# Four-batch Mamba block and routed experts: VectorE's small items put between dBu and the scans, positions laid out anew, the turned dBu path from the second batch on

## What was changed

On VectorE an item of the agenda no longer stands right behind the scans of its own step: it waits until the next plain step, and runs there between the multiplications (`inject`) and the scans; the gating of the batch before (`tail_yz`) stands there too. The first batch has no turned steps any more (26 turned steps become 20), and what prepares them (the transposed B and dtu) is made from the second batch on. Moments and norm of batch 1 run ahead of the loop; fronts, tails and expert weights have new positions; the scatters go 2 to a step instead of 4; waits and counts for the transposed dtu and B follow, since they start one batch later; and TensorE turns the second half of dBu after the step's other items where VectorE has items in the two steps before.

```diff
--- before.py
+++ after.py
@@ -42,11 +42,11 @@
     PADL = K - 1
 
 
-    EXPERTS = 1
+    EXPERTS = 0, 6, 7, 7, 9, 9, 10, 10, 11, 11, 12, 12, 13, 14, 15, 16
     RING = 3
     STAGES = 4
     PAIR = 2
-    SCATTERS = 4
+    SCATTERS = 2
     LOADED = 3
     FREE = 47
     LAG = 2
...
@@ -263,22 +263,17 @@
 
             return (psF[0], psF[0]) if b < B - 1 else (psX[0], psX[1])
 
-        FRONT = (("front_moments", 0), ("front_root", 0), ("front_norm", 1), ("front_turn", 2), ("front_conv0", 3),
-                 ("front_conv1", 4), ("front_conv2", 5), ("front_conv3", 6), ("front_silu", 7), ("front_z", 7),
-                 ("front_xproj", 8), ("front_uD", 8), ("front_low", 9), ("front_bc", 10), ("front_dt", 10),
-                 ("front_parts", 10), ("front_abs", 11), ("front_exp", 12), ("front_rounding", 13), ("front_sub", 13),
-                 ("front_log", 13), ("front_add", 13), ("front_dtu", 14), ("front_res", 15))
-
-        def front_at(b, name, at):
-
-            if b > 1:
-                return NS * (b - 1) + at - 2
-            return NS * (b - 1) + (at - 2 if at >= 6 else 3 if at == 4 else 4 if at == 5 else at)
-
-        TAIL = (("tail_turn0", 0), ("tail_turn1", 1), ("tail_proj", 2), ("tail_moments", 3), ("tail_root", 4),
-                ("tail_norm", 5), ("tail_xeT", 6), ("tail_base", 7), ("tail_aff", 7), ("tail_choose", 8),
-                ("tail_gate", 9), ("tail_rank", 9), ("tail_place", 10), ("tail_hot", 11), ("tail_sigm", 11),
-                ("tail_bias", 12), ("tail_b2", 13))
+        FRONT = (("front_moments", -3), ("front_root", -2), ("front_norm", -1), ("front_turn", 0), ("front_conv0", 1),
+                 ("front_conv1", 2), ("front_conv2", 3), ("front_conv3", 4), ("front_silu", 5), ("front_z", 5),
+                 ("front_xproj", 6), ("front_uD", 6), ("front_low", 7), ("front_bc", 8), ("front_dt", 9),
+                 ("front_parts", 8), ("front_abs", 9), ("front_exp", 10), ("front_rounding", 11), ("front_res", 11),
+                 ("front_log", 11), ("front_sub", 12), ("front_add", 12), ("front_dtu", 13), ("turn_B", 14),
+                 ("turn_dtu", 15))
+
+        TAIL = (("tail_turn0", 0), ("tail_turn1", 1), ("tail_proj", 2), ("tail_moments", 2), ("tail_root", 3),
+                ("tail_norm", 4), ("tail_xeT", 5), ("tail_base", 5), ("tail_aff", 6), ("tail_choose", 6),
+                ("tail_gate", 7), ("tail_rank", 7), ("tail_sigm", 8), ("tail_place", 8), ("tail_hot", 9),
+                ("tail_bias", 10), ("tail_b2", 11))
         TAIL_LAST = (("tail_turn0", 0), ("tail_turn1", 0), ("tail_proj", 1), ("tail_moments", 1), ("tail_root", 2),
                      ("tail_norm", 2), ("tail_xeT", 3), ("tail_aff", 4), ("tail_choose", 4), ("tail_gate", 4), ("tail_sigm", 4),
                      ("tail_rank", 5), ("tail_place", 5), ("tail_base", 5), ("tail_hot", 6), ("tail_bias", 7),
...
@@ -287,7 +282,8 @@
         agenda = [[] for _ in range(LAST + 1)]
         for b in range(1, B):
             for name, at in FRONT:
-                agenda[front_at(b, name, at)].append((name, b))
+                if b > 1 or at >= 0:
+                    agenda[NS * (b - 1) + at].append((name, b))
         routed = []
         for b in range(B):
             begin = NS * (b + 1) + (3 if b < B - 1 else 1)
...
@@ -302,17 +298,14 @@
                             for i, rows_ in enumerate(blocks):
                                 agenda[begin + at + i // pace].append(("scatter", rows_))
                             routed.append(begin + at + (len(blocks) - 1) // pace)
-        for b in range(B):
-            agenda[max(NS * b - 3, 0)].append(("turn_B", b))
-            agenda[max(NS * b - 2, 1)].append(("turn_dtu", b))
-        for k in range(2 * E):
-            agenda[EXPERTS + k].append(("turn_expert", k))
+        for k, at in enumerate(EXPERTS):
+            agenda[at].append(("turn_expert", k))
         agenda[1].append(("load_x", 2))
         agenda[NS + 1].append(("load_x", 3))
         for q in range(RING, B * NS // PAIR):
             agenda[PAIR * (q - RING) + 3].append(("load_C", q))
         for b in range(1, B):
-            agenda[front_at(b, "front_bc", dict(FRONT)["front_bc"])].insert(0, ("store_C", b))
+            agenda[NS * (b - 1) + dict(FRONT)["front_bc"]].insert(0, ("store_C", b))
 
 
 
...
@@ -366,7 +359,7 @@
 
         def by_token(n):
 
-            return (n % NS % 2 == 1 and n % NS >= (5 if n < NS else 3) and n < B * NS - 1)
+            return n > NS and n % NS >= 3 and n % 2 == 1 and n < B * NS - 1
 
         TURNED = [n for n in range(B * NS) if by_token(n)]
 
...
@@ -387,6 +380,13 @@
             if by_token(n):
                 return psX[lead[n]] if c else psB
             return psX[lead[n] ^ c]
+
+        VECTOR_ITEMS = ("tail_moments", "tail_norm", "tail_choose", "tail_place", "route", "front_moments", "front_norm",
+                        "front_low", "front_rounding")
+
+        def vector_items_in(n):
+
+            return any(name in VECTOR_ITEMS for k in (n - 2, n - 1) for name, _ in agenda[k])
 
         def steps(n, have):
 
...
@@ -548,8 +548,10 @@
             def front_turn(b):
                 if b == 0:
                     pe.wait_ge(S["win_ok"], 1)
+                elif b == 1:
+                    pe.wait_ge(S["rv_ok"], 2)
                 else:
-                    pe.wait_ge(S["dtuT_ok"], NC * b)
+                    pe.wait_ge(S["dtuT_ok"], NC * (b - 1))
                 pe.wait_ge(S["xh_ok"], b + 1)
                 for j in range(TB):
                     t = pe.transpose(psU[:, j * P:(j + 1) * P], xh[:, j, :], ident[:, :])
...
@@ -620,8 +622,7 @@
 
             def turn_B(b):
 
-                if b:
-                    pe.wait_ge(S["rv_ok"], 2 * b + 2)
+                pe.wait_ge(S["rv_ok"], 2 * b + 2)
                 pe.wait_ge(S["bc_ok"], b + 1)
                 for j in range(TB):
                     t = pe.transpose(psF[1][:, j * NS:(j + 1) * NS], bc[0:NS, j * P:(j + 1) * P], ident[0:NS, 0:NS])
...
@@ -630,9 +631,7 @@
             def turn_dtu(b):
 
                 pe.wait_ge(S["dtu_ok"], b + 1)
-                pe.wait_ge(S["BT_ok"], b + 1)
-                if b == 0:
-                    pe.wait_ge(S["rv_ok"], 2)
+                pe.wait_ge(S["BT_ok"], b)
                 for c in range(NC):
                     for j in range(TB):
                         t = pe.transpose((psF[1], psU)[c][:, j * P:(j + 1) * P], dtu[b % 2][:, c, j * P:(j + 1) * P],
...
@@ -812,14 +811,16 @@
                     spread_B(n + 1)
                 if LAG <= n < B * NS:
                     sum_state(n - LAG)
-                if by_token(n + 1):
-                    turn_dBu(n + 1, 1)
-                elif n + 1 < B * NS and by_token(n):
+                if n + 1 < B * NS and by_token(n):
                     spread_B(n + 1)
                 if n == B * NS:
                     for i in range(n - LAG, n):
                         sum_state(i)
+                if by_token(n + 1) and not vector_items_in(n):
+                    turn_dBu(n + 1, 1)
                 steps(n, have)
+                if by_token(n + 1) and vector_items_in(n):
+                    turn_dBu(n + 1, 1)
 
 
         @block.scalar
...
@@ -965,25 +967,25 @@
                        .then_inc(S["dA_ok"], 1)
 
             def turn_B(b):
-                act.wait_ge(S["BT_mm"], b + 1)
-                if b >= 2:
+                act.wait_ge(S["BT_mm"], b)
+                if b > 2:
                     act.wait_ge(S["dBuT_ok"], turned_before((b - 1) * NS))
                 act.activation(BT[b % 2][:, :, :].rearrange("p j s -> p (j s)"), psF[1][:, 0:TB * NS], ACT.Copy)\
                    .then_inc(S["BT_ok"], 1)
 
             def turn_dtu(b):
-                if b:
+                if b > 1:
                     act.wait_ge(S["dBuT_ok"], turned_before(b * NS))
                 for c in range(NC):
-                    act.wait_ge(S["dtuT_mm"], NC * b + c + 1)
+                    act.wait_ge(S["dtuT_mm"], NC * (b - 1) + c + 1)
                     act.activation(dtuT[:, c, :, :].rearrange("p j d -> p (j d)"), (psF[1], psU)[c][:, :], ACT.Copy)\
                        .then_inc(S["dtuT_ok"], 1)
 
             def weigh(n):
 
                 b, s = divmod(n, NS)
-                act.wait_ge(S["dtuT_ok"], NC * (b + 1))
-                act.wait_ge(S["BT_ok"], b + 1)
+                act.wait_ge(S["dtuT_ok"], NC * b)
+                act.wait_ge(S["BT_ok"], b)
                 act.wait_ge(S["turned_mm"], NC * turned_before(n))
                 for j in range(TB):
                     t = act.activation(dBuT[:, j, :, :], dtuT[:, :, j, :], ACT.Copy, scale=BT[b % 2][:, j, s:s + 1])
...
@@ -1060,7 +1062,9 @@
             weights_0()
             front_root(0)
             vectors()
+            front_res(0)
             front_hT(0)
+            front_root(1)
             front_silu(0)
             front_bc(0)
             front_abs(0)
...
@@ -1069,7 +1073,6 @@
             decay(0)
```

(41 more changed lines are left out.)

## The computation

```python
# selective scan, DI = 256 channels, NS = 16 states, per batch
h   = layernorm(x_norm) * gamma + beta
xin, z = split(h @ in_proj_w.T)
u   = silu(causal_depthwise_conv(xin, conv_w, 4 taps) + conv_b)
dt, Bm, Cm = split(u @ x_proj_w.T)
dt  = softplus(dt @ dt_proj_w.T + dt_b)
dA  = exp(dt * A[s]);  dBu = dt * u * Bm[s]
h_s[t] = dA[t] * h_s[t-1] + dBu[t]          # for each of 16 states
y   = (sum_s h_s * Cm[s] + u * D) * silu(z)
x1  = residual + y @ out_proj_w.T
# routed feed-forward, 8 experts, one expert for each token (argmax of x @ centroids)
out = x1n + gate * ffn_expert(layernorm(x1n))  # relu MLP 128 -> 512 -> 128, gated by a sigmoid
```

## Baseline

| what | value |
|---|---|
| median of 3 runs | 436.55 us (431.81 to 436.68) |
| profiled execution, its own time | 435.48 us |
| span of its trace | 433.5 us |
| busy: PE / VectorE / ScalarE / GpSimd | 310.6 / 301.0 / 284.8 / 225.0 us |
| mean granted TensorE clock | 0.841 of full speed |
| two scans on VectorE, lines L1238 (102 + 26) | 119.6 + 31.3 us |
| multiplications for dBu, L1227 (38 + 38) | 24.4 + 24.3 us |
| first scan starts, last scan starts | 41.3 us, 348.3 us |

### Profiler output for the unedited kernel

One profiled execution on the slowest core, in us unless ns is written; L12 is line 12 of the kernel. 1 busy time (PEld: TensorE's weight loads), 2 busy tenths in 40 slices (PEclk: granted clock), 3 DMA queues, 4 the chain that ended last, 5 costly groups with the idle time before them and its releaser, 6 DMA issues. The chain is left out here.

```text
span 433.5 us, 6638 instructions
## 1 busy us (share of the span) xinstructions
PE 310.6 (72%) x1940; PEld 256.8 (59%) x1940; DVE 301.0 (69%) x577; ACT 284.8 (66%) x632; POOL 225.0 (52%) x200
## 2 busy tenths in 40 slices
PE   3871397895658978675897770859988888967970
PEld 2430384674555746564575570748978888866870
DVE  5237984767897899999789999886799853312001
ACT  3259656879946795984479595427999646744760
POOL 5000374385955657694565668886455730171303
PEclk9995689869869985685998657758999999999995
DMA  7954211031222202111120210173432155255632
GB/s 208 349 153 145 73 51 48 2 101 49 57 65 72 76 22 80 48 48 48 57 91 8 93 49 6 38 257 111 170 123 99 69 170 168 81 157 174 208 116 56
DMA packets 36562, 43.31 MB, mean 100 GB/s; under 512 B 3034, under 2 KB 26051, under 8 KB 36528
## 3 DMA queue, kind: packets, MB, share of 16 engines
q1 hardware_dynamic: 34528, 40.33, 28.5%
q0 software_dynamic: 1200, 2.30, 1.8%
q10 hardware_dynamic: 800, 0.27, 0.2%
HBM read 25.99 MB, written 7.08 MB: 76 GB/s over the span
## 5 line engine op out<-in xcount | busy, mean ns | idle before, releaser
L1488 POOL TENSOR_TENSOR hC_room<-hs_room,Cb 128x512 f32<-128x512 f32 x127 | 158.6, 1272 | 121.3 <-DVE hs_room L1238 111.6
L1238 DVE TENSOR_TENSOR_SCAN hs_room<-dA,psX 128x512 f32<-128x512 f32 x102 | 119.6, 1202 | 9.6 <-PE psX L650 9.2
L657 PE MATMUL psY<-ident,hC_room 128*128 128x128 f32 x512 | 84.3, 320 | 0.0
L657 PEld LDWEIGHTS psY<-ident,hC_room 128*128 128x128 f32 x512 | 74.2, 169 | 9.0 <-issue 7.6
L650 PE MATMUL psB<-ident,dBuT 128*128 128x128 f32 x104 | 21.5, 343 | 37.8 <-ACT dBuT L989 22.4
L989 ACT ACTIVATE dBuT<-dtuT,BT 128x256 f32<-128x256 f32 x104 | 44.2, 502 | 5.2 <-PE psX L650 5.2
L618 PE MATMUL psB<-parts,pick 96*128 96x512 bf16 x38 | 16.8, 443 | 39.9 <-DVE psX L1227 34.0
L964 ACT ACTIVATE dA<-room,Aneg 128x512 f32<-128x512 f32 x64 | 42.4, 714 | 2.7 <-DVE hs_room L1238 2.5
L964 ACT ACTIVATE dA<-dt,Aneg 128x512 f32<-128x512 f32 x64 | 42.8, 727 | 1.7 <-DVE hs_room L1238 1.6
L650 PEld LDWEIGHTS psB<-ident,dBuT 128*128 128x128 f32 x104 | 14.9, 173 | 46.0 <-ACT dBuT L989 28.5
L786 PE MATMUL psF<-w_raw,hh 128*128 x296 | 40.6, 281 | 1.3 <-ACT room L1050 0.6
(11 more groups left out here) (248 smaller groups left out, 588.7 us busy)
## 6 DMA issues: line engine op xcount, KB each, us to landing
Cb<-c_rows SPq DMA_DIRECT2D x32, 512.0 KB, 3.7
w1s<-w_raw SPq DMA_DIRECT2D x37, 259.0 KB, 2.4
w_raw<-in_L_ffn_w_dram SPq DMA_DIRECT2D x16, 256.0 KB, 5.9
x_tiles<-xe SPq DMA_DIRECT2D x7, 256.0 KB, 4.2
room<-x_tiles SPq DMA_DIRECT2D x5, 256.0 KB, 3.4
y_tiles<-room SPq DMA_DIRECT2D x5, 256.0 KB, 3.1
xt<-in_L_attn_x_dram SPq DMA_DIRECT2D x4, 256.0 KB, 3.5
out_dram<-base SPq DMA_DIRECT2D x8, 128.0 KB, 1.9
```

The lines of the kernel that those rows point to most:

```text
L657: t = pe.matmul(psY[:, j, c * P:(c + 1) * P], src[:, c, j * P:(j + 1) * P], ident[:, :], start=first and j % 2 == 0 and c == 0, stop=True, ...
L1238: dve.tensor_tensor_scan(hs[n % AHEAD][:, c, :], dA[n % AHEAD][:, c, :], dBu_bank(n, c)[:, :], 0.0, ALU.mult, ALU.add).then_inc(S["h_ok"], 1)
L1488: pool.tensor_tensor(hC[n % AHEAD][:, c, :], hs[n % AHEAD][:, c, :], Cb[n // PAIR % RING][:, n % PAIR, :], ALU.mult).then_inc(S["hC_ok"], 1)
```

## A guess before measuring

VectorE was taken to set the pace from 41 to 349 us, with ScalarE, PE and GpSimd mostly following. From 436.5 us, 11 us (first batch) and 5 us (later batches) came off: 420 us, range 407 to 433.

## On the chip

Run time went down by 4.0%.

The kernel after takes 416.63 us (median of 4 runs, 415.61 to 418.1); the one before, with one more run beside it, 434.18 us (430.96 to 436.68). The ratio is 0.960, 95% interval 0.951 to 0.969: faster by 4%. The span of the trace fell from 433.5 to 416.4 us.

What follows compares the result with a forecast made beforehand.

Steps and rivals of the forecast that it cites:

- The sum: Whole kernel: 436.5 us less 11 us in the first batch and 5 us in the later ones, giving 420 us.
- The terms of the first batch: First batch's loop: 54.6 us of plain steps, 11.4 us of items, 4 to 5 us for expert weights; about 70.5 us.
- two other items: VectorE's items that stay in the first batch's loop besides moments and norm: low 2.1 us and rounding 1.2 us.
- The step on the turned steps of the first batch: First batch, VectorE: longest waits for the spread B (3.75 and 3.38 us) stand there; without turned steps, 16 x 3.41 us.
- The moments and the norm of batch 1 ahead of the loop: Before the first batch's loop: both move to where VectorE has idle time; no separate size given.
- The waits behind steps with two expert weights: First batch: 4 to 5 us added for the steps in which two expert weights are turned.
- The later batches: Batches after the first: their work stays; 1.7 us of idle time saved per batch, 5 us in all.
- The 1.37 us wait behind the gating: Later batches, VectorE before the second scan of the first turned step: wait follows the gating, which now goes ahead.
- The waits for the spread B: Later batches, VectorE: a small part may go with the items' new places, within the 1.7 us per batch.
- The rival: Later batches: delayed scans and late items cost about 1 us per step pair (21); about 446 us; over 2% slower, 0.08.
- From the end of the last scan on: From 349 us on: nothing changes; the expert tiles take the last 84 us.

## Afterwards

### Why the prediction was right in sum, and where its steps were off

Two things make the gain, which took the kernel from 434.2 to 416.6 us. First, the first batch became 11.5 us shorter, counted from first scan to first scan (82.1 to 70.6 us). Most of this comes from the moments and the norm of batch 1, which now run ahead of the loop, and from the plain steps: with these two changes alone the first batch took 73.0 us. Second, the new loop on VectorE, the new positions and TensorE's new order, all together, took 9.3 us from the later three batches (230.9 us without them, 221.6 us with them). Against the kernel before this shows as only 4.6 us (226.2 to 221.6 us), since with plain steps the later batches measured 5 us longer. By whole kernels: the first pair of changes alone gave ratio 0.983, everything gave 0.960.

| kernel | ratio to the kernel before | first batch, us | later three, us | of this VectorE idle, us |
|---|---|---|---|---|
| before | 1 | 82.1 | 226 | 26 |
| first batch without turned steps | 0.994 | 79.4 | 231 | 28 |
| the same, moments and norm of batch 1 ahead of the loop | 0.983 | 73.0 | 231 | 28 |
| new loop on the old positions | 1.024 | 80.7 | 237 | 49 |
| the same with TensorE's new order | 1.016 | 80.1 | 236 | 44 |
| new positions, old loop, old order | 1.019 | 73.0 | 246 | 51 |
| new positions, new loop, old order | 0.975 | 73.4 | 227 | 39 |
| after | 0.960 | 70.6 | 222 | 30 |

The last three have the plain first batch and the two items ahead of the loop too. A stretch of one trace can be off by about 3 us: two kernels that run the same program through the first batch took 73.4 and 70.6 us for it, at different granted clocks.

- The sum. 420 us was forecast, 416.6 measured. The first batch was given 11 us of the gain, the later batches 5; they brought 11.5 and 4.6 us by their scans. The agreement is in part luck, as the next points show.
- The terms of the first batch. The prediction counted 16 plain steps of 3.41 us, 8.1 us for the moments and the norm of batch 2, 3.3 us for two other items, and 4 to 5 us of waits behind steps with two expert weights. The plain steps and the 3.3 us were right. The moments and the norm took 1.7 and 2.3 us and not 3.9 and 4.2, since they no longer ran beside products of GpSimd; VectorE's waits for the spread B came to 7.1 us in 3, and one for ScalarE to 1.2 us. The two errors, 4 us too much and 4 us too little, cancel.
- The step on the turned steps of the first batch failed. The prediction put VectorE's idle time there down to them. Without turned steps its idle time in the first batch did fall, from 17.7 to 9.6 us, but the six steps also cost VectorE their multiplications (busy 64.4 to 69.8 us), so that the first batch took 79.4 us instead of 82.1 and the kernel 431.7 us (ratio 0.994). And 6.3 us of waits for the spread B remained; the longest, 3.40 us, stands behind a projection of the front that waited for ScalarE.
- The moments and the norm of batch 1 ahead of the loop were in the sum, without a weight of their own. With plain steps and these two, the kernel took 428.6 us and the first batch 73.0 us: they were worth 6.4 us of the first batch by the traces and 4.7 us of the kernel by the ratios, the largest part that a run isolates. They run in time in which VectorE waited before the loop anyway; the first scan stayed at 40 to 41 us.
- The waits behind steps with two expert weights did not matter in the end: with one weight in each of steps 1 to 16 the first batch fell to 67.8 us, but the kernel took 416.8 us, the same.
- The later batches were given 5 us for the right size by the wrong term. The 1.37 us wait behind the gating went, as forecast (the waits of VectorE for the turned dBu from 112 to 335 us fell from 8.1 to 1.2 us). The waits for the spread B, of which a small part was to go, grew: 11.4 us in 7 before, 18.7 us in 7 after. VectorE's idle time rose by 4.3 us in all. What fell is its busy time, by 8.8 us with the same work, and the prediction had no such term: it took the length of small items from the trace as fixed. A 1.19 us operation of the norm beside GpSimd's product takes 0.17 us once that has ended.
- This fall alone does not pay, though. VectorE's busy time in the later three batches fell in every kernel with the new loop or the new positions (to between 187.9 and 195.7 us), and most in the slowest, the new loop on the old positions; there the idle time rose by more (25.8 to 48.7 us). What the right positions and order do is to keep the idle time low, at 30 us in the kernel after.
- The rival, that delayed scans and late items cost more than the first batch gains, had its mechanism right for half of the change. The new loop alone, on the old positions, took 444.2 us (ratio 1.024), and with TensorE's new order of the turned dBu 442.6 us. The new positions with the old loop and TensorE's old order took 442.8 us, though they have the faster first batch. The prediction did not see that loop and positions are one thing: the one without the other is slower than the kernel before by 7 to 10 us. TensorE's order is worth less: without it the kernel took 425.6 us, 6 to 9 us more than with it, and part of that lies in the first batch, where the order changes nothing.
- From the end of the last scan on, nothing was to change: 84.0 us before, 83.0 us after.

What stays open: which of the new positions of front and tail are needed was not tried one by one, nor was the scatters' new pace. In the fourth batch 1.3 us were lost, which is within what a stretch can be off. The trace after has two long waits of VectorE for the spread B near its start. The one of 5.9 us, up to 259.1 us, follows a wait of TensorE of 5.5 us for GpSimd, which issued two scatters (1.0 us each) ahead of its product. The one of 5.7 us, up to 282.3 us, follows a wait of TensorE of 3.7 us for ScalarE's part of an expert tile, and ScalarE had waited there for the load of the expert's weights. No run isolates either.

### What to carry to other kernels

Where one engine runs a loop and, between its rounds, small chained items, place the items behind the operation that frees the other engines' buffer (here the multiplication that empties psB), not ahead of it; a block of items ahead of it stopped TensorE for its whole length (7.0 us in one case). But the place and the positions of those who wait for the items have to be moved together: either alone was slower than the kernel before (by 1.6 to 2.4%); the order of TensorE's own work then gave 6 to 9 us more. Judge such a trial by the idle time and not by the busy time alone. And look for items of the first round that can run in idle time ahead of the loop; they were the cheapest 5 to 6 us here.

### What was not expected of the hardware

A small operation of VectorE (128x8, two inputs in SBUF) took 0.17 us by itself and 1.19 us when a product of GpSimd was running, and ended together with that product. Operations with one tensor input were held too: in the kernel after, one on a 128x4 tile took 1.70 us and ended as a GpSimd operation did, where it took 0.24 us at 102.3 us.

```profile
172.31 1.70 DVE L1144 TENSOR_SCALAR vv<-mv 128x4 f32<-128x4 f32 x1
```

One of this kind, in the kernel that differs from the one before only in its plain first batch, took 3.2 us: it began 0.7 us ahead of two products in a row and ended with the second. In the batches after the first, 200.3 us of busy VectorE became 191.5 us with the same work, so a busy time in the page is not a fixed cost: part of it is waiting that no wait shows.
